# Transformer layer on eight cores: TensorE's order of score and value matmuls within a round

### What is the reference?

```
xn = layernorm(x)
# attention, 16 heads, keys of 16, values of 64
queries, keys, values = l2norm(queries), l2norm(keys), l2norm(values)
sim  = einsum('bhid,bhjd->bhij', queries, keys)
attn = square(relu(sim))
aggr = einsum('bhij,bhjd->bhid', attn, values)
out  = tanh_norm(aggr) * tanh(silu(gates))      # then @ Wout
# experts: 16 routed (combine weights from a router) and 2 shared, each 256 -> 128 -> 256
h  = silu(x @ gate_w) * (x @ up_w);  yo = h @ down_w
x + attention(xn) + experts(xn)
```

### What was edited?

In each of the 16 rounds TensorE now issues the scores of the round's first step, the values of the older first step, the scores of the second step and the values of the older second step. Until now it issued both values and then both scores. In round 0 there are no values. No operation, buffer or wait is added or taken away, and the other engines' programs are as they were.

```diff
@@ -1748,11 +1748,12 @@
                         turn_tokens(nb, 1)
                     if not last and i == R_AT:
                         router(nb)
+                    scores(b, 2 * i, free)
                     if i:
                         values(b, 2 * i - 2)
+                    scores(b, 2 * i + 1, free)
+                    if i:
                         values(b, 2 * i - 1)
-                    scores(b, 2 * i, free)
-                    scores(b, 2 * i + 1, free)
                 pe.wait_ge(hf_done, upto(b, EA, E))
                 gate_up(b, "g", E, turns[0])
                 down(b, E - 1)
```

### What does the profiler show before the change?

The page is one execution under the profiler, slowest core; times in us unless marked ns, Lnnn a source line. Parts: engine busy times, 40 slices in busy tenths (PEclk is TensorE's granted clock), DMA queues, the critical chain, the costliest instruction groups (busy, mean ns, idle before and its releaser), DMA issues.

```text
span 401.1 us, 5970 instructions; the slowest of 8 cores (394.6 to 401.1 us)
## 1 busy us (share of the span) xinstructions
PE 351.3 (88%) x2000; PEld 182.9 (46%) x2000; DVE 300.7 (75%) x575; ACT 223.9 (56%) x343; POOL 120.7 (30%) x93
## 2 busy tenths in 40 slices
PE   1999576877699899999999949999999999999994
PEld 1465132223255435443545736454454445445473
DVE  3689899999998998899667963556655875645863
ACT  3675735434479575757757612564644545464941
POOL 0058069455314311111111532211216412121173
PEclk9999889889999989999999978999999999999999
DMA  7968996301011053110026965010214102002031
GB/s 198 307 238 139 120 322 216 101 26 26 26 30 53 1 132 78 29 26 29 3 76 115 129 159 104 2 27 28 53 26 97 37 26 53 28 8 85 18 106 52
DMA packets 19965, 33.38 MB, mean 83 GB/s; under 512 B 2720, under 2 KB 12064, under 8 KB 19040
## 3 DMA queue, kind: packets, MB, share of 16 engines
q1 hardware_dynamic: 19936, 33.01, 34.0%
HBM read 29.72 MB, written 3.28 MB: 82 GB/s over the span
## 4 chain that ended last, share of the span: by engine, by line
issue 59%; POOL 18%; DVE 8%; DMA 5%; PE 5%; SPq 2%; ACT 1%; POOLq 0%; DVEq 0%
POOL hl L1397 8%; POOL v_sb L1390 3%; DMA kt<-qk_rows 3%; POOL qk_st L1409 3%; PE wk L1437 2%; DMA id<-ident 2%; SPq L420 2%; POOL sq_u L1409 1%; DVE x_sb L561 1%; POOL sq_a L1409 1%; DVE ring L694 1%; DVE hf L713 1%; PE acc L1624 1%; DVE slots L820 1%; DVE vn_a L604 1%
## 5 line engine op out<-in xcount | busy, mean ns | idle before, releaser
L694 DVE TENSOR_TENSOR ring<-ring 128x1024 f32<-128x1024 f32 x64 | 81.5, 1275 | 47.5 <-ACT ring L1211 47.2
L1397 POOL TENSOR_TENSOR hl<-hf,hh 128x512 f16<-128x512 f32 x36 | 43.7, 1213 | 218.1 <-ACT hh L1227 218.1
L1543 PE MATMUL av<-ring,v_sb 128*64 128x512 f32 x256 | 65.6, 630 | 10.8 <-DVE ring L694 10.7
L1211 ACT ACTIVATE ring<-sim_pair 128x1024 f32<-128x1024 f32 x64 | 65.1, 1018 | 15.6 <-PE sim_pair L1524 11.5
L1437 PE MATMUL wk<-xh,slots 128*128 128x512 f16 x260 | 68.9, 388 | 4.7 <-DVE slots L820 3.8
L1227 ACT ACTIVATE hh<-hf 128x512 f16<-128x512 f32 x36 | 22.6, 628 | 67.3 <-DVE hf L713 67.3
L1567 PE MATMUL acc<-slots,hh 128*128 128x256 f16 x144 | 39.2, 272 | 3.1 <-POOL hl L1397 2.3
L1437 PEld LDWEIGHTS wk<-xh,slots 128*128 128x128 f16 x260 | 23.0, 99 | 38.4 <-issue 16.9
L1437 PE MATMUL wk<-xl,slots 128*128 128x512 f16 x130 | 39.3, 384 | 0.0
L1569 PE MATMUL acc<-slots,hl 128*128 128x256 f16 x144 | 39.2, 272 | 0.0
L1568 PE MATMUL acc<-slots,hh 128*128 128x256 f16 x144 | 39.2, 272 | 0.0
(11 more groups left out here) (275 smaller groups left out, 653.5 us busy)
## 6 DMA issues: line engine op xcount, KB each, us to landing
comb<-comb_rows SPq DMA_DIRECT2D x32, 256.0 KB, 3.9
slots<-w_exp SPq DMA_DIRECT2D x6, 1152.0 KB, 15.8
comb<-head_rows SPq DMA_DIRECT2D x32, 128.0 KB, 3.0
raw_wa<-wa SPq DMA_DIRECT2D x2, 1024.0 KB, 15.6
qt<-qk_rows SPq DMA_DIRECT2D x16, 128.0 KB, 5.3
kt<-qk_rows SPq DMA_DIRECT2D x16, 128.0 KB, 9.0
qk_rows<-qk_st SPq DMA_DIRECT2D x6, 256.0 KB, 2.9
x_sb<-x SPq DMA_DIRECT2D x2, 512.0 KB, 10.9
```

Source lines behind the costliest of these rows:

```text
L694: tt(tiles, tiles, tiles, ALU.mult).then_inc(square_done, 2)
L1211: a(ring[:, 2 * s % NR_:2 * s % NR_ + 2, :], sim_pair[s % 2][:, :, :], ACT.Relu).then_inc(relu_done, 2)
L1397: tt(hl[:, n % 2, :], hf[:, n % 2, :], hh[:, n % 2, :], ALU.subtract).then_inc(h_lo, 1)
L1543: ins = mm(av[64 * half:64 * half + 64, :], v_sb[:, j, h * DV:(h + 1) * DV], ring[:, (2 * s + half) % NR_, :], start=(j == 0), stop=(j == ...
```

### What were the times without the change?

| | us |
|---|---|
| median of 3 runs (lowest, highest) | 404.94 (403.02, 405.59) |
| the profiled execution: time | 402.84 |
| the profiled execution: span of its slowest core | 401.1 |
| PE busy in that span | 351.3 (88%) |
| DVE busy | 300.7 (75%) |
| ACT busy | 223.9 (56%) |
| POOL busy | 120.7 (30%) |

### What was predicted before the run?

The prediction took TensorE to bound the second item, and VectorE and TensorE to share the limit in the first. It summed 3 + 2 + 3.5 - 3 = 5.5 us slower, 410.5 us, range 403 to 417.

### What happened to the run time?

The edit cost 2.2% of the run time.

| | before | after |
|---|---|---|
| median, us (runs) | 404.55 (4) | 415.21 (4) |
| lowest to highest | 403.02 to 405.59 | 411.37 to 430.03 |
| ratio (95%) | | 1.0218 (1.0141 to 1.0295) |

The ratio is 8.8 us on 404.55, so 413.4 us; it leaves out runs in which cores had a lower clock, which the median of after still has. The profiled execution took 417.59 us because one core, core 6, ran longer at a lower granted clock than the rest; the other seven spans are 404.9 to 410.5 us. So core 7 is read here, beside core 7 of before, and medians over the eight cores where a number is for the whole kernel.

What follows compares the result with a forecast made beforehand.

Steps and rivals of the forecast that it cites:

- The switching price: TensorE's matmuls: each change between kinds of tile leaves about 0.1 us exposed; five changes a round, not three, cost 0.2 us.
- 3 us for the second item: Second item's 15 rounds with values: 0.2 us of switching a round, absorbed by nothing, adds 3 us.
- 2 us of switching in the first item: First item: switching adds about 2 us, since half of the rounds have slack on TensorE.
- 3.5 us for uncovered waits in query/key rounds: Four query/key rounds: first scores wait for VectorE's last bank read; three at 1.0 to 1.5 us, one absorbed.
- A gain of 3 us from earlier scores: First scores come about 1.9 us earlier, so values wait less for squares; 3 us credited of 10.7 us of waits.
- The strongest way to the other side: First item paced by the scores-to-values loop, switching free: about 399 us; faster by over 1% was given 0.13.

### Why was the prediction right, and where its terms were off?

The kernel became 2.2% slower (ratio 1.0218, 1.0141 to 1.0295), about 8.8 us on 404.55. The forecast was slower, 410.5 us with a range of 403 to 417, and the measured median of 415.21 us lies in it, as do the 413.4 us of the ratio. Two causes, both named by the forecast, are of like size. The first lies in the rounds of the first item in which a projection for the next item stands in the bank of the first scores: the scores now come in front of the last read of that bank, and all of TensorE's program waits behind them. Where the old order was kept in rounds 7 to 11 of the first item alone, the kernel took 407.95 us, and the slip at the end of the first item was 1.1 us, not 5.8 (the slip is how much later `hidden` of a round starts than in the kernel before, by the median of the cores). These five rounds cost 4.7 us, of which 1.25 at most is the price of their changes of tile. The second cause is, in the main, that price in all other rounds: 2.9 us in the second item and 1.1 in the rest of the first.

Point by point:

- *The switching price, 0.1 us a change between kinds of tile and 0.2 a round.* The mechanism was right and the size a little small. The stretch from the first score or value matmul to the gate was 2.41 us in the rounds before and 2.66 to 2.67 after, by the median of the cores, so two more changes cost 0.25 us. It goes with the number of changes and not with what comes first: with both scores ahead of both values it was 2.41 us again, and with values first in turn it was 2.66. The Trainium skill, "TensorEngine Tiling (Array Packing)", section Key Properties, says "Mode switching requires drain"; this trace agrees that a switch costs time, 0.125 us each as the mean of the two added in a round.
- *3 us for the second item, where nothing absorbs the switching.* The size was right, in part by luck: it lasted 119.0 us on every core before and 121.9 after, and 121.9 also with the new order in the second item alone. But the stretches grew by 4.4 us in sum over its 15 rounds (one wait of 0.65 us for VectorE's read of the head norms in round 8 is in that), more than forecast, and 1.5 us of it were absorbed, which the forecast ruled out. Four waits of the down matmuls for GpSimd, 0.8 us in sum, are gone from the second item; the rest was not traced.
- *2 us of switching in the first item.* Not shown to be off. Outside rounds 7 to 11 the first item slipped by 1.1 us, and inside them up to 1.25 us more may be switching: 1.1 to 2.4 in all. In its rounds 2 to 5 the slip was 0.0, since VectorE sets the pace there (busy for 14.94 of 15 us).
- *3.5 us for uncovered waits in query/key rounds.* The mechanism was right, and the size, 3.4 to 4.7 us measured, about right or small; one place was not foreseen. The medians of the waits in front of the first scores are 0.07, 1.59, 1.77 and 1.04 us in the query/key rounds 7 to 10, and 0.88 before in round 9. In round 11 there are 1.28 us, for ScalarE's copy of a value projection (L1145) out of the same bank. The forecast looked at the query/key projections only, though the list of what the scores wait for names the value projections of rounds 11 to 14 as well. It also said that a wait further on would absorb one of them. That happened in part: after round 8, TensorE used to wait 2.27 us for relu, and this wait was gone.
- *A gain of 3 us from earlier scores.* This is the step that failed: nothing of it reached the time. TensorE's idle time in front of the values did shrink in the first rounds, from 10.6 to 8.2 us in rounds 1 to 5 by the mean of the cores, but these are rounds in which VectorE was full before and after. By the median of the cores `hidden` of rounds 2 to 5 of the first item started within 0.05 us of where it did.

The lines behind that last point are the windows of core 7, before (first) and after (second), with the busy times of PE, PEld, DVE, ACT and POOL:

```profile
75.00:90.00 15.00, 11.19 (x68) 5.64 (x65) 14.94 (x21) 8.63 (x14) 10.03 (x7) 1.00 0.08 21
```

```profile
75.00:90.00 15.00, 12.47 (x63) 5.53 (x62) 14.94 (x22) 8.37 (x13) 10.08 (x7) 0.88 0.11 26
```

TensorE has slack in both and VectorE in neither. So the forecast's sum of 5.5 us was short of the measured 8.8 by the gain of 3 us that wasn't there. Its two losses in the first item, 2 and 3.5 us, were 5.8 us together. That the time fell into the range is owed to its width: the sum had a good third of the loss missing. The strongest way to the other side, about 399 us from a shorter loop of scores, relu, square and values, did not come about: in the first item where that loop waits, VectorE sets the pace, and in the second TensorE does.

Part of the 4.7 us is lost clock, and the cores tell it apart. From `hidden` of round 8 to that of round 12 of the first item the kernel before took 40.5 us on seven cores, and so did the kernel with the old order kept in rounds 7 to 11, on seven cores too. The changed kernel took 44.1 us on cores 1, 2, 5 and 7, and 45.7 to 49.3 us on cores 0, 3, 4 and 6, which ran at half the clock for a while behind their waits in rounds 9 to 11. The waits were the same, 1.74 to 1.80, 1.04 and 1.28 us on all eight. So 3.6 us come without that loss of clock, which adds 1.6 to 5.2 us on four cores and 0.8 to the median. Core 6, with the most of it, set the time of this execution. The windows of two cores behind the wait of 1.04 us in round 10, core 0 (first) and core 7 (second), with the granted clock third from the end:

```profile
158.90:161.90 3.00, 3.00 (x8) 0.58 (x7) 1.44 (x6) 2.50 (x4) 0.12 (x1) 0.50 0.40 96
```

```profile
158.70:161.40 2.70, 2.62 (x12) 0.62 (x12) 2.60 (x6) 0.98 (x3) 1.26 (x1) 1.00 0.61 141
```

In round 8 TensorE waited 1.59 us and then had a low clock on all eight cores (0.53 to 0.67 on core 7), and its stretch from the first scores to the gate took 4.24 us by their median, not 2.66. What this is worth stays open, since no core was without it. With values first in turn one core had it in round 8 beside round 9, and at 43.6 us between the same two `hidden` it was hardly later than those with it in round 9 alone, 43.3 to 43.5.

### What carries over to other kernels?

Before matmuls are put in turn, count in each order the changes between full, row and column tiles: here two more cost 0.25 us a round in both orders tried, and in the stage bound by TensorE 2.9 of 4.4 us reached the time. Then list for every bank that the moved matmul overwrites who reads it last and when that ends, and ask which work stood in between and covered the read. A wait that shrinks in a stage in which another engine is full is no gain. Read the granted clock core by core: the slowest core sets the time, and here it was one that ran at half the clock behind the new waits.

### What did the runs show of the hardware?

The price of a change of tile came out the same everywhere: 2.41 us for a stretch with three changes and 2.66 to 2.67 with five, in both items, in six kernels. The second item's length was equal on all eight cores to 0.1 us in five of them; with both scores first it was 125.3 us on three cores and 126.8 to 127.0 on the five that ran at half the clock for a while in it.

After waits of like length the granted clock was not alike. With the new order, TensorE's wait of 1.59 us in round 8 was followed by these windows (core 7):

```profile
134.00:135.80 1.80, 0.28 (x3) 0.20 (x2) 1.80 (x8) 1.80 (x5) 0.17 (x1) 1.00 0.01 5
135.80:138.00 2.20, 2.12 (x8) 0.43 (x8) 2.20 (x2) 0.79 (x1) 2.20 (x2) 0.67 0.00 0
138.00:140.10 2.10, 2.10 (x6) 0.30 (x4) 2.10 (x2) 1.12 (x2) 1.42 (x2) 0.53 0.00 0
```

In the kernel before, a longer wait, of 2.27 us up to 140.30, was followed by the full clock:

```profile
138.00:140.30 2.30, 0.03 (x1) 0.00 (x1) 1.06 (x1) 1.37 (x3) 0.00 (x0) 1.00 0.08 12
140.30:142.30 2.00, 2.00 (x10) 0.94 (x11) 1.95 (x4) 2.00 (x4) 0.00 (x0) 1.00 0.91 262
```

That was core 7. On core 6 of the same execution the same wait of 2.27 us was followed by half the clock:

```profile
141.00:144.00 3.00, 2.96 (x8) 1.04 (x8) 2.92 (x5) 2.15 (x4) 0.00 (x0) 0.50 0.69 207
```

A clock of 0.50 is the lower of TensorE's two levels, 1.2 of 2.4 GHz. Here the length of a wait alone did not tell whether it came: the wait of 1.04 us was followed by it on core 0 of the changed kernel, and one of 2.27 us by the full clock on core 7 of the kernel before.
